# Self attention's values product: four 32-column strips instead of zero-padded 128-column operands

**Trace summary.** One profiled execution on the slowest core, in us unless ns is written; L12 is line 12 of the kernel. 1 busy time (PEld: TensorE's weight loads), 2 busy tenths in 40 slices (PEclk: granted clock), 3 DMA queues, 4 the chain that ended last, 5 costly groups with the idle time before them and its releaser, 6 DMA issues.

```text
span 883.6 us, 16647 instructions
## 1 busy us (share of the span) xinstructions
PE 833.9 (94%) x4440; PEld 684.7 (77%) x4440; DVE 571.1 (65%) x2002; ACT 432.0 (49%) x1443; POOL 395.8 (45%) x438
## 2 busy tenths in 40 slices
PE   4699999999999999899999999999999999999997
PEld 3487877878787867678888788888788888888773
DVE  5855454645555464777777667677576677677787
ACT  3655556555564577334444434444344444444642
POOL 6643433434443344465445455545355555554200
PEclk9699999999999999999999999999999999999998
DMA  9811101010101101430121211211211211200002
GB/s 313 206 31 42 47 12 59 0 59 0 59 24 36 47 1 49 132 107 29 35 83 37 85 36 36 83 36 30 79 36 36 83 36 46 73 14 7 8 1 95
DMA packets 49344, 49.21 MB, mean 56 GB/s; under 512 B 2672, under 2 KB 37632, under 8 KB 49296
## 3 DMA queue, kind: packets, MB, share of 16 engines
q1 hardware_dynamic: 48784, 47.56, 17.6%
q0 software_dynamic: 512, 1.14, 0.4%
HBM read 38.20 MB, written 10.49 MB: 55 GB/s over the span
## 4 chain that ended last, share of the span: by engine, by line
PE 72%; issue 14%; DVE 6%; POOL 3%; ACT 3%; DMA 0%; POOLq 0%; DVEq 0%; ACTq 0%
PE bank L1199 10%; PE bank L1201 10%; PE bank L1200 10%; PE bank L1482 6%; PE bank L1478 6%; PE bank L1479 6%; PE bank L1418 6%; PE bank L1207 5%; PE bank L1335 3%; POOL probs L400 3%; PE bank L1321 3%; PE bank L1511 2%; PE bank L1509 2%; PE bank L1508 2%; PE bank L1187 1%
## 5 line engine op out<-in xcount | busy, mean ns | idle before, releaser
L400 POOL TENSOR_TENSOR probs<-exps,rsums 128x256 f32<-128x256 f32 x256 | 162.8, 649 | 199.2 <-DVE rsums L826 198.3
L541 ACT ACTIVATE exps<-neg_scores,neg_max 128x128 f32<-128x128 f32 x512 | 199.3, 393 | 12.9 <-DVE neg_max L818 12.9
L1199 PE MATMUL bank<-xn2T_l,wq_h 128*128 128x512 f32 x256 | 106.2, 415 | 1.5 <-DVE X L902 0.8
L736 ACT CAST pT_h<-bank 128x512 fp32r<-128x512 f32 x64 | 37.4, 585 | 137.1 <-PE bank L1207 137.1
L1201 PE MATMUL bank<-xn2T_h,wq_l 128*128 128x512 f32 x256 | 101.2, 395 | 0.0
L1478 PE MATMUL bank<-wo_l,oT_h 128*128 128x512 f32 x256 | 100.6, 393 | 0.3 <-issue 0.3
L1200 PE MATMUL bank<-xn2T_h,wq_h 128*128 128x512 f32 x256 | 100.8, 394 | 0.0
L1479 PE MATMUL bank<-wo_h,oT_h 128*128 128x512 f32 x256 | 99.8, 390 | 0.0
L740 ACT CAST oT_h<-bank 128x512 fp32r<-128x512 f32 x64 | 37.5, 587 | 122.7 <-PE bank L1511 122.7
L541 ACT ACTIVATION_READ_ACCUMULATOR exps<-neg_scores,neg_max 128x1 f32 x512 | 97.2, 190 | 0.0
L474 POOL TENSOR_TENSOR Q<-ra,rb 128x512 f32<-128x512 f32 x64 | 83.9, 1311 | 18.1 <-DVE rb L1014 18.1
(11 more groups left out here) (174 smaller groups left out, 1862.0 us busy)
## 6 DMA issues: line engine op xcount, KB each, us to landing
ring<-in_L_xattn_Wq SPq DMA_DIRECT2D x32, 256.0 KB, 2.8
ring<-in_L_xattn_Wo SPq DMA_DIRECT2D x32, 256.0 KB, 2.6
k_cross<-kxT SPq DMA_DIRECT2D x8, 512.0 KB, 3.2
v_cross<-vx SPq DMA_DIRECT2D x8, 512.0 KB, 2.6
k_g<-k_cross SPq DMA_DIRECT2D x8, 512.0 KB, 4.4
v_in<-v_cross SPq DMA_DIRECT2D x8, 512.0 KB, 5.5
X<-in_x SPq DMA_DIRECT2D x8, 256.0 KB, 7.4
cx<-in_ctx SPq DMA_DIRECT2D x8, 256.0 KB, 2.6
```

The source lines that it names most:

```text
L400: nc.gpsimd.tensor_tensor(probs[:, i, h], exps[:, i, h], rsums[:, i, h].unsqueeze(2).to_broadcast([P, UH // 2, P]), ALU.mult)\
L541: last = nc.scalar.activation(exps[:, i, h, :], neg_scores[:, i, h, :], ACT.Exp, bias=neg_max[:, i, h:h + 1], scale=-1.0, accum_out=sums[: ...
L1199: nc.tensor.matmul(ps, a_h, b_l, start=(first and t == 0), stop=False)
```

**Old kernel.**

| | before |
|---|---|
| time, median of 3 runs | 885.53 us (881.62 to 885.57) |
| span of the profiled execution (its own time is not listed apart from the three) | 883.6 us |
| TensorE matmul busy | 833.9 us, 94% |
| VectorE / ScalarE / GpSimd busy | 65% / 49% / 45% |
| share of the chain that ended last: TensorE | 72% |
| the same: the values product's line, L1321 | 3% |
| L1321: instructions, busy | 512, 68.3 us |

**Reference program.**

```python
q = _apply_rope((x @ Wq).reshape(b, t, 32, 16).transpose(0, 2, 1, 3), cos, sin)
k = _apply_rope((x @ Wk).reshape(b, t, 8, 16).transpose(0, 2, 1, 3), cos, sin)
v = (x @ Wv).reshape(b, t, 8, 16).transpose(0, 2, 1, 3)
k_h, v_h = jnp.repeat(k, 4, axis=1), jnp.repeat(v, 4, axis=1)
scores = jnp.einsum('bhqd,bhkd->bhqk', q, k_h) / math.sqrt(16)
scores = jnp.where(causal[None, None], jnp.finfo(scores.dtype).min, scores)
attn = jax.nn.softmax(scores, axis=-1)
ctx = jnp.einsum('bhqk,bhkd->bhqd', attn, v_h)      # the product that is changed
return ctx.transpose(0, 2, 1, 3).reshape(b, t, 512) @ Wo
```

**Modification.** The values product writes each head's result to a strip of 32 partitions of the bank, with 32 stationary columns (16 of values, 16 of zeros), and takes one head a strip; the two slots that share a region add up in it, the even value heads first and the odd ones second. The tile `vz` is laid out for that and is filled by two copies instead of one; the constant `rows`, which places the key heads, gets the matching order of heads.

```diff
-VZ = 9 * SD
+VW = 2 * SD
+VHALF = GH * VW + SD
@@
-        vz = one("vz", [P, NG * VZ])
+        vz = one("vz", [P, 2 * VHALF])
@@
-                nc.scalar.copy(vz[:].rearrange("p (g c) -> p g c", c=VZ)[:, :, 0:SD],
-                               vs[:].rearrange("p (g d) -> p g d", d=SD)).then_inc(v_ready, 1)
+                for half in range(2):
+                    to = vz[:, half * VHALF:half * VHALF + GH * VW].rearrange("p (i c) -> p i c", c=VW)[:, :, 0:SD]
+                    done = nc.scalar.copy(to, vs[:].rearrange("p (i e d) -> p i e d", e=2, d=SD)[:, :, half, :])
+                done.then_inc(v_ready, 1)
@@
                 for i in range(UH):
-                    g = UH * half + i
-                    done = nc.tensor.matmul(bank[4][:, j * P:(j + 1) * P], vz[:, g * P:(g + 1) * P],
-                                            probsT[:, u % 2, i, :], start=(g == 0), stop=(g == NG - 1))
+                    at = half * GH * VW + i * VW
+                    done = nc.tensor.matmul(bank[4][i * VW:(i + 1) * VW, j * P:(j + 1) * P], vz[:, at:at + VW],
+                                            probsT[:, u % 2, i, :], start=(half == 0), stop=(half == 1))
@@
-    rows = (np.arange(P)[:, None] // SD == np.arange(NG)[None, :]).astype(f)
+    slots = np.arange(NG)
+    rows = (np.arange(P)[:, None] // SD == (2 * (slots % UH) + slots // UH)[None, :]).astype(f)
```

**Predicted.** TensorE was taken to bound self attention; over 64 slots the shorter values product would save 28 us with strips side by side or 19 us otherwise, 20 us likeliest, giving 865 us, between 848 and 890 us.

**Outcome.** Run time went down by 1.7%.

The changed kernel takes 870.03 us (median of 4 runs, 869.63 to 871.0) against 885.55 us (881.62 to 887.16); the ratio is 0.9833, with a 95% interval of 0.9809 to 0.9856. The span of its profiled execution is 867.9 us, and its own time 869.72 us.

A forecast was written before the change was run, and what follows sets the result against it.

The forecast's parts named there:

- the strips fully side by side: Values product in self attention: all four strips overlap, about 0.37 us a slot instead of 0.81, saving 28 us in all.
- each matmul's second half holding up the next strip: Values product in self attention: five instruction times stay, 0.51 us a slot, saving 19 us in all.
- the 0.17 us on the way out: End of each slot's values product: perhaps 0.17 us until the last matmul has left the array, within the 0.37 us.
- its way to slower: Values product: strips don't overlap and each width change empties the array, 0.17 us twice a slot, 907 us; slower, chance 0.14.
- three matmuls with 64 stationary columns: Evidence from the profile before: these follow full-width matmuls at the usual step, against the array emptying at each change.
- the chain of the softmax leaves room: Self attention, between last probabilities and their transposes: 1.5 us of slack against under 0.5 us taken.

**Why the prediction was right in its mechanism, and its gain 4.5 us too large.**

The prediction was 865 us, between 848 and 890 us, from a likeliest gain of 20 us. The kernel took 870.03 us against 885.55 us, 15.5 us less. The 20 us were picked between two cases of the product alone: 28 us with the strips fully side by side, and 19 us with each matmul's second half holding up the next strip. (The second case leaves out the 0.17 us on the way out that the first one counts; with it, it would save 8 us.) The strips did run fully side by side. What took the rest away, waits for other engines and the way into the strips, stood at nothing in the sum, so that 20 us came as near as it did is in part luck.

**The main cause of the gain: the strips work side by side.** The step from the product's first instruction to the next matmul fell from 0.81 us to 0.355 us in six of a row's eight slots (in the other two, where TensorE also waits, from 1.33 to 1.04 us and from 0.91 to 0.36 us). Of its eight instructions four are under way within 0.04 us; before, two were within 0.18 us. With two strips of the same 32-column operands the step was 0.565 us (877.81 us in all), and with four strips used twice 0.575 us (877.72 us): the time goes by the instructions on one strip, about 0.11 us each, and not by their number in all or by the width of the load. The prediction's 0.37 us for four strips side by side was right. Its other case, that each matmul's second half holds up the next strip, didn't occur: two strips issued one after the other took no longer than two that alternate. The Trainium skill says in "TensorEngine Tiling (Array Packing)", section Key Properties, that tiles operate independently; the trace agrees, with 0.22 us for a second set of four.

**Not in the sum: the way into the strips.** The prediction counted a fixed time on the way out only (0.17 us; measured about 0.14 us). The first strip instruction also starts 0.32 to 0.33 us after the matmul ahead of it, where the full-width product started after 0.23 us; where the matmul ahead is a short one, 0.20 us after it and not 0.11 us. That is 0.09 us in seven of the eight slots (in the eighth it is 0.51 us in both kernels, as the product waits for ScalarE there), some 5 us in all. It is seen in every kernel with strips, whether two or four, and not in the full-width product with two heads left out. The prediction had such a price, 0.17 us at each change, only in its way to slower, and had argued against it from three matmuls with 64 stationary columns that follow full ones with no gap; that row didn't carry over. The traces show one thing that changes with it: the full-width product's first stationary load started 0.23 us ahead of its matmul (197.43 and 197.66 us), beside the matmul ahead, while the first load of the strips starts only with its own matmul (both at 191.39 us). The same section of the Trainium skill says that a change of the tiling mode drains the engine; the 0.09 us and the 0.14 us are what such a change may be, but no run here shows what else TensorE does in them.

**The step that failed: "the chain of the softmax leaves room".** The prediction read 1.5 us of slack between the last probabilities of the third slot and their transposes, took it for all eight slots, and took this chain for the only one. As TensorE is busy for 49.17 of 50 us, it counted all that TensorE is spared as gain unless another engine's chain ends last, and looked for such a chain in that one slot. In a row, the time from one slot's values product to the next one's should then have fallen eight times by the net gain of 0.455 − 0.09, about 0.36 us. Five of these stretches fell by 0.32 to 0.60 us. Three didn't move: second to third, fourth to fifth and sixth to seventh slot took 4.90, 5.05 and 4.30 us before and 4.90, 5.05 and 4.29 us after. A row lost 39.50 − 37.55 = 1.95 us, where eight full gains are 2.9 us. That it is no cost of the strips shows in the kernel before with two of each slot's four heads left out, where TensorE's product is as short (0.365 us) without strips: the same three stretches stay at 4.90, 5.05 and 4.29 us, and it takes 868.88 us.

In the first of the three the softmax did have room: the third slot's transposes come 1.15 us behind the product where they came after 1.59 us, and still 1.17 us after the probabilities. But the projection of the next row behind them waits for the low part of its transposed input, which VectorE makes behind the keys' rotation. With that operation moved ahead by one, and the strips kept, the stretch fell to 4.56 us, and with it the row from 37.55 to 37.21 us; the kernel took 867.15 us.

In the other two the softmax leaves too little room. Read as the prediction read it, but in all eight slots of the kernel before, the slack is 1.2, 0.7, 1.5, 1.2, 0.25, 1.4, 0.05 and 0.05 us. The seventh slot's first score matmul, last scaled probabilities and transposes, before and then after:

```profile
217.55 0.48 PE L1199 MATMUL bank<-kTz_l,qT_h 128*128 128x512 f32 x1
...
221.38 0.61 POOL L400 TENSOR_TENSOR probs<-exps,rsums 128x256 f32<-128x256 f32 x1 [0.15 <-DVE rsums L826]
...
222.05 0.66 PE L1207 MATMUL bank<-ident,probs 128*128 128x128 f32 x4
```

```profile
210.16 0.50 PE L1202 MATMUL bank<-kTz_l,qT_h 128*128 128x512 f32 x1
...
214.00 0.61 POOL L401 TENSOR_TENSOR probs<-exps,rsums 128x256 f32<-128x256 f32 x1 [0.15 <-DVE rsums L829]
...
214.67 0.66 PE L1210 MATMUL bank<-ident,probs 128*128 128x128 f32 x4 [0.29 <-POOL probs L401]
```

From the scores to the scaled probabilities it is 4.44 us before (217.55 to 221.99) and 4.45 us after (210.16 to 214.61), and in the fifth slot the same. The transposes follow 0.05 us later (in the fifth slot 0.25 us before, 0.05 us after). The scores are computed two slots ahead, so over two stretches this chain comes earlier by one shortened product, while TensorE's own work would by two: from the fifth slot's product to the seventh slot's transposes it is 5.31 us before and 4.86 us after. That the chain holds these two stretches is read from the traces; no run shortened it. The eighth slot's stretch moved by 0.32 us in spite of its 0.05 us; why isn't traced.

The sum of the parts: 64 × 0.455 = 29 us from the product, less 5 us at the entry, less about 10 us given back, is the 13.5 us by which TensorE is ahead at the first matmul behind the last values product (348.87 us before, 335.36 us after). The 10 us are what is left over. Of them, 5.6 us lie in the second to seventh rows, 0.9 us in each. Some 4 us lie in the first row, which got only 0.72 us shorter, and in the last one, whose seven stretches together got only 0.70 us shorter. What the first row loses beyond the others lies in its first stretch, which took 5.07 and 5.30 us in the kernels without strips and 5.14 to 6.23 us in those with them; why isn't traced. The other 2 us between the two kernels aren't shown to come from the change: 1.5 us of the two profiled executions are a fall of TensorE's clock in cross attention, shown in the last section. Executions with the same mean granted clock, 0.988, agree with the smaller gain: spans of 879.8 to 881.3 us before (four executions taken with the experiments) and of 867.6 and 867.9 us after.

The trace before had the signs of it. The seventh slot's probabilities ended 0.05 us before their transposes, which were themselves late: 0.36 us behind the last score matmul, where 0.23 us is usual. In the stretch from the second to the third slot, the transposes were followed after 0.47 us, and in the first slot after 0.36 us. Such a gap of 0.1 us, which no wait in the view names, said here that two chains arrive together, and that the other one was next.

**What to carry to other kernels.**

Zero-padded operands that put narrow results side by side on the partitions can be replaced by column strips: here the matmuls then cost by the longest queue on one strip, plus a fixed price at each entry and exit (0.09 and about 0.14 us), so gather as much strip work as possible between full-width matmuls. Before summing a gain over all repetitions of a loop, go through each different slot of it, and ask in each what arrives just behind TensorE: here a row's slack went from 1.5 us in one slot to 0.05 us in another, and two stretches with a gap of 0.1 us in the trace before gave the whole gain back. Stretches that keep their length to 0.04 us across kernels with different work show a foreign bound better than any list of waits, and moving one operation on the other engine then shows which.

**What the runs showed of the hardware.**

The clock can move a comparison of two profiles by more than a microsecond. From the end of self attention to 834 us of the span before, a part which the change doesn't touch, both kernels run in step (the kernel after 13.4 to 13.5 us ahead, but for a fall of the clock that both have near 500 us) up to one place, where the kernel after gains a further 1.5 us. TensorE waited there for VectorE for 2.05 us before and 2.16 us after, and only before did the granted clock fall behind that wait, to 0.66 over 4 us. Before (the stretch with its granted clock, and the wait):

```profile
628.00:632.00 4.00, 2.82 (x7) 2.24 (x8) 2.22 (x10) 1.96 (x9) 0.00 (x0) 0.66 0.51 160
```

```profile
629.18 0.75 PE L1511 MATMUL bank<-pT_l,v_h 128*128 128x512 f32 x1 [2.05 <-DVE pT_l L841]
```

And after:

```profile
615.00:617.00 2.00, 1.16 (x5) 0.99 (x6) 1.53 (x9) 0.56 (x2) 0.00 (x0) 1.00 0.90 272
```

```profile
615.84 0.50 PE L1514 MATMUL bank<-pT_l,v_h 128*128 128x512 f32 x1 [2.16 <-DVE pT_l L844]
```

The granted clock is at its higher level, 2.4 GHz, where it is 1.00, and partly at 1.2 GHz where it is 0.66. So of the 15.7 us between the two spans, about 1.5 us are this fall and not the change.
